# Third layer's experts: from every token through all eight to sorted tiles through one

## The diff under test

The router's flow also turns xn into rows and stores them in DRAM. `dispatch` takes the place of `top_two` and `turn_rows`: it sorts the 6400 assignments (two per padded node) by expert, pads each expert's to whole tiles of 128 slots (57 tiles at most) and derives, for every slot, the row to gather, the row to write, and for every tile its expert. `routed` gathers a tile's rows, turns them, runs the two layers with the matrices of the tile's expert, whose number is read into a register, and scatters the 128 result rows to DRAM; empty slots write to spare rows. A last flow reads both result rows of each node back, blends them by their weights, turns them and adds them to x. The first layer keeps the former way, under the new name `route_dense`.

```diff
+def tiles_of(count, experts):
+
+    return (count + experts * (P - 1)) // P
...
+def dispatch(kit, name, logits, experts, probs_weight, share, source, dest, owner):
...
+                act.wait_ge(high, 1)
+                nc.scalar.activation(marks[:, :, 0, :], hot_hi[:], ACT.Copy, scale=node_1[:, 0:1]).then_inc(marked_row, 1)
...
+            @block.tensor
+            def _(pe):
+                pe.wait_ge(chosen, 1)
+                flat = both[:].rearrange("p t e -> p (t e)")
+                nc.tensor.matmul(ps_in[:, 0:NT * E_], kit.later[:], flat, start=True, stop=True)
+                nc.tensor.matmul(ps_all[:, 0:NT * E_], kit.ones[:], flat, start=True, stop=True).then_inc(counted, 1)
+                pe.wait_ge(marked_row, 1)
+                pe.wait_ge(marked_tile, 1)
+                for k in range(KT):
+                    pe.wait_ge(low, k + 1)
+                    ins = nc.tensor.matmul(ps_map[:, 0:2 * HI], hot_lo[:, k, :], marks[:, k].rearrange("p j h -> p (j h)"),
+                                           start=k == 0, stop=k == KT - 1)
+                ins.then_inc(mapped, 1)
+
+            @block.vector
+            def _(dve):
+                link = Chain(dve, chain)
+                v = nc.vector
+                link(v.tensor_reduce(t[:], logits, X, ALU.max))
+                v.tensor_tensor(p[:], logits, bcast(t[:], E_, 2), ALU.subtract).then_inc(ready, 1)
...
+                for j in range(2):
+                    link(v.tensor_reduce(m[j][:], p[:], X, ALU.max))
+                    link(v.tensor_tensor(eq[:], p[:], bcast(m[j][:], E_, 2), ALU.is_equal))
+                    link(v.tensor_tensor(eq[:], eq[:], code[:], ALU.mult))
+                    link(v.tensor_reduce(t[:], eq[:], X, ALU.min))
+                    link(v.tensor_tensor(one[:, j], code[:], bcast(t[:], E_, 2), ALU.is_equal))
+                    if j == 0:
+                        link(v.scalar_tensor_tensor(out=p[:], in0=one[:, 0], scalar=-2.0, in1=p[:], op0=ALU.mult,
+                                                    op1=ALU.add))
+                v.tensor_tensor(both[:], one[:, 0], one[:, 1], ALU.add).then_inc(chosen, 1)
...
+                link(v.tensor_copy(all_e[:].rearrange("p e t -> p t e"), ps_all[:, 0:NT * E_].rearrange("p (t e) -> p t e", e=E_)))
+                link(v.tensor_tensor_scan(run[:].rearrange("p e t -> p (e t)"), gap[:].rearrange("p e t -> p (e t)"),
+                                          all_e[:].rearrange("p e t -> p (e t)"), 0.0, ALU.mult, ALU.add))
...
+                link(v.tensor_tensor(base[:], ps_in[:, 0:NT * E_].rearrange("p (t e) -> p t e", e=E_),
+                                     run[:].rearrange("p e t -> p t e"), ALU.add))
+                link(v.scalar_tensor_tensor(out=base[:], in0=bcast(first[:], NT, 1), scalar=float(P), in1=base[:],
+                                            op0=ALU.mult, op1=ALU.add))
+                link(v.tensor_tensor(spot[:], one[:], bcast(base[:], 2, 1), ALU.mult))
+                link(v.tensor_reduce(pos[:], spot[:].rearrange("p j t e -> p (j t) e"), X, ALU.add))
+                link(v.tensor_copy(pos_i[:], pos[:]))
+                link(v.tensor_single_scalar(pos_i[:], pos_i[:], 7, ALU.arith_shift_right))
+                link(v.tensor_copy(hi_f[:], pos_i[:]))
+                link(v.scalar_tensor_tensor(out=lo_f[:], in0=hi_f[:], scalar=-float(P), in1=pos[:], op0=ALU.mult, op1=ALU.add))
+                v.tensor_tensor(hot_hi[:], bcast(hi_f[:], HI, 2), bcast(kit.iota[:, 0:HI], KT, 1),
+                                ALU.is_equal).then_inc(high, 1)
+                dve.wait_ge(high, 1)
+                v.tensor_tensor(marks[:, :, 1, :], hot_hi[:], bcast(kit.tile_no[:, 0:KT], HI, 2),
+                                ALU.mult).then_inc(marked_tile, 1)
+                dve.wait_ge(marked_tile, 1)
+                for k in range(KT):
+                    v.tensor_scalar(hot_lo[:, k, :], iota_b[:], lo_f[:, k:k + 1], None, ALU.is_equal).then_inc(low, 1)
+
+                link(v.tensor_tensor(begun_[:], bcast(first[0:1, :], MT, 1), bcast(kit.tile_no[0:1, 0:MT], E_, 2), ALU.is_le))
+                link(v.tensor_reduce(owns[:], begun_[:], X, ALU.add))
+                link.note(v.tensor_scalar(owner, owns[:], -1.0, None, ALU.add))
...
+                link(v.tensor_copy(token[:], ps_map[:, 0:HI]))
+                link(v.scalar_tensor_tensor(out=full[:], in0=ps_map[:, HI:2 * HI], scalar=float(P), in1=token[:],
+                                            op0=ALU.mult, op1=ALU.add))
...
+                v.scalar_tensor_tensor(out=source, in0=token[:], scalar=-1.0, in1=empty[:], op0=ALU.add, op1=ALU.add)
+                v.scalar_tensor_tensor(out=dest, in0=full[:], scalar=-1.0, in1=spare[:], op0=ALU.add, op1=ALU.add)
...
+def routed(kit, name, tokens, result, weights, biases, last_bias, source, dest, owner, func, beside=None):
...
+    EX = weights[0].shape[1]
+    hid = len(weights) - 1
+    RING, OUT = 8, 4
+    LAG = 2 * hid + 1
+    BANKS = 2 if hid == 1 else 1
...
+        def owners(only):
...
+                    held[n] = nc.values_load_multi_w_load_instructions(
+                        owner[:, n * 8:min(n * 8 + 8, MT)], engines=[only], min_val=0, max_val=EX - 1,
+                        skip_runtime_bounds_check_because="a count of 1 to EX experts begun, less one")[1]
...
+            def _(pool):
+                for i in range(MT + RING):
+                    if i < MT:
+                        if i >= RING:
+                            pool.wait_ge(turned, i - RING + 1)
+                        pool.indirect_dma_start(got[:, i % RING, :], None, tokens, bass.IndirectOffsetOnAxis(
+                            source[:, i:i + 1], 0)).then_inc(arrived[i % RING], 16)
+                    j = i - RING
+                    if j >= 0:
+                        pool.wait_ge(rowed, j + 1)
+                        pool.indirect_dma_start(result, bass.IndirectOffsetOnAxis(dest[:, j:j + 1], 0),
+                                                rows[:, j % OUT, :], None).then_inc(scattered[j % OUT], 16)
...
+                def turn(j):
+                    pe.wait_ge(arrived[j % RING], 16 * (j // RING + 1))
+                    if j >= BANKS:
+                        pe.wait_ge(copied, j - BANKS + 1)
+                    for f in range(2):
+                        ins = nc.tensor.transpose(ps_t[:, j % BANKS, f * P:(f + 1) * P], got[:, j % RING, f * P:(f + 1) * P],
+                                                  kit.ident[:])
+                    ins.then_inc(turned, 1)
+
+                def layer(j, l):
+                    if l:
+                        pe.wait_ge(raised[l - 1], j + 1)
+                    else:
+                        pe.wait_ge(copied, j + 1)
+                    if j >= BANKS:
+                        pe.wait_ge(kept[l], j - BANKS + 1)
+                    src = hidden[l - 1] if l else got_t
+                    for f in range(2):
+                        ins = nc.tensor.matmul(ps_h[l][:, j % BANKS, 0:D], src[:, j % 2, f, :],
+                                               weights[l][:, ds(of(j), 1), f, :].squeeze(1), start=f == 0, stop=f == 1,
+                                               skip_group_check=True)
+                    ins.then_inc(made[l], 1)
+
+                def turn_hidden(j, l):
+                    pe.wait_ge(kept[l], j + 1)
+                    if j >= BANKS:
+                        pe.wait_ge(raised[l], j - BANKS + 1)
+                    for f in range(2):
+                        ins = nc.tensor.transpose(ps_ht[l][:, j % BANKS, f * P:(f + 1) * P], drawn[l][:, j % 2, f * P:(f + 1) * P],
+                                                  kit.ident[:])
+                    ins.then_inc(bent[l], 1)
+
+                def out(j):
+                    pe.wait_ge(raised[hid - 1], j + 1)
+                    if j >= BANKS:
+                        pe.wait_ge(rowed, j - BANKS + 1)
+                    for f in range(2):
+                        ins = nc.tensor.matmul(ps_o[:, j % BANKS, 0:D], hidden[hid - 1][:, j % 2, f, :],
+                                               weights[hid][:, ds(of(j), 1), f, :].squeeze(1), start=f == 0, stop=f == 1,
+                                               skip_group_check=True)
+                    ins.then_inc(result_made, 1)
+
+                for i in range(MT + LAG):
+                    if present(i):
+                        turn(i)
+                    for l in range(hid):
+                        if present(i - 1 - 2 * l):
+                            layer(i - 1 - 2 * l, l)
+                        if present(i - 2 - 2 * l):
+                            turn_hidden(i - 2 - 2 * l, l)
+                    if present(i - LAG):
+                        out(i - LAG)
+
+            @block.scalar
+            def _(act):
+                of = owners(mybir.EngineType.Activation)
+                for i in range(MT + LAG):
+                    for l in range(hid):
```

(262 more changed lines are left out.)

11 lines of the change are left out of this document (8 added, 3 removed).

## The program it belongs to

```python
logits = tokens.astype(jnp.float32) @ router_w.astype(jnp.float32).T
probs = jax.nn.softmax(logits, axis=-1)
rw, re = jax.lax.top_k(probs, TOP_K)          # TOP_K = 2
rw = rw / jnp.maximum(rw.sum(-1, keepdims=True), 1e-12)
combine = jnp.zeros((N, E), tokens.dtype).at[jnp.arange(N)[:, None], re].set(rw)
out = tokens
for e in range(E):                            # E = 8
    h = jax.nn.gelu(tokens @ w1[e] + b1[e], approximate=False)
    y = h @ w2[e] + b2[e]
    out = out + combine[:, e:e + 1] * y
return out
```

## Baseline

| What | Value |
|---|---|
| time, median of 3 runs | 6938.1 us (6935.31 to 6941.87) |
| span of the profiled execution | 7624.5 us |
| mean granted TensorE clock in it | 0.806 |
| TensorE matmuls busy | 5477.4 us, 72% |
| VectorE busy | 3788.4 us, 50% |
| ScalarE busy | 2917.8 us, 38% |
| GpSimd busy | 3185.7 us, 42% |

### Profiler output for the unedited kernel

The page is one execution under the profiler, slowest core; times in us unless marked ns, Lnnn a source line. Parts: engine busy times, 40 slices in busy tenths (PEclk is TensorE's granted clock), DMA queues, the critical chain, the costliest instruction groups (busy, mean ns, idle before and its releaser), DMA issues. The chain is left out here.

```text
span 7624.5 us, 84609 instructions
## 1 busy us (share of the span) xinstructions
PE 5477.4 (72%) x21806; PEld 3599.0 (47%) x21806; DVE 3788.4 (50%) x9408; ACT 2917.8 (38%) x8107; POOL 3185.7 (42%) x3157
## 2 busy tenths in 40 slices
PE   3434355667897788877885668899768876888767
PEld 2222233344554566654453444555555553555544
DVE  6676355552211699985344323412356674545601
ACT  4454177761222244420113333122256664555211
POOL 3747455535464366630016651200066624555111
PEclk9999766678898877778987779699856666787588
DMA  3424211110100455530013321110133333333223
GB/s 105 131 82 131 74 38 39 42 29 3 52 21 25 135 159 158 159 97 13 9 55 88 91 78 28 41 40 26 36 101 106 106 78 96 88 90 92 57 95 89
DMA packets 270909, 568.93 MB, mean 75 GB/s; under 512 B 86158, under 2 KB 137282, under 8 KB 264386
## 3 DMA queue, kind: packets, MB, share of 16 engines
q0 software_dynamic: 134496, 314.63, 16.4%
q1 hardware_dynamic: 136034, 249.90, 10.0%
HBM read 519.28 MB, written 45.00 MB: 74 GB/s over the span
## 5 line engine op out<-in xcount | busy, mean ns | idle before, releaser
L1296 POOL DMA_INDIRECT L_edges_rows<-scratch_L_kv,L_edges_index x416 | 481.9, 1158 | 353.3 <-PE L_edges_ps_sum L1572 236.3
L1296 POOL DMA_INDIRECT L3b_edges_rows<-scratch_L3b,L3b_edges_index x416 | 396.4, 953 | 506.5 <-PE L3b_edges_ps_sum L1572 300.2
L1296 POOL DMA_INDIRECT L3a_edges_rows<-scratch_L3a,L3a_edges_index x416 | 442.8, 1064 | 386.4 <-DMA L3a_edges_last<-order_dst_last 154.1
L504 POOL DMA_INDIRECT scratch_by_dst<-dst_record,dst_dest x400 | 447.0, 1117 | 339.3 <-issue 107.7
L1296 POOL DMA_INDIRECT L_edges_rows<-scratch_L,L_edges_index x416 | 410.0, 986 | 327.4 <-DVE L_edges_msg L1343 187.3
L523 POOL DMA_INDIRECT scratch_by_src<-src_record,src_dest x400 | 385.4, 964 | 329.9 <-issue 113.5
L681 POOL DMA_INDIRECT L_edges_rows<-scratch_L,L_edges_index x416 | 393.6, 946 | 308.4 <-PE L_edges_ps_sum L693 110.1
L3119 ACT ACTIVATE L_experts_hidden<-L_experts_ps_h,L_eb_sb 128x400 f32<-128x400 f32 x320 | 187.7, 593 | 619.5 <-PE L_experts_ps_h L3081 453.7
L3129 DVE TENSOR_TENSOR L_experts_gated_h<-L_experts_hidden,L_experts_share_rows 128x800 f32<-128x800 f32 x112 | 111.0, 992 | 620.1 <-ACT L_experts_hidden L3119 609.4
L1437 DVE TENSOR_TENSOR L_acc<-L_edges_ps_sum,L_acc 128x264 f32 (+1 forms) x832 | 359.8, 432 | 117.5 <-DVE L_acc L1437 58.0
L693 PE MATMUL L_edges_ps_sum<-L_edges_rows,L_edges_hot 128*128 128x256 f32 x832 | 269.0, 464 | 193.3 <-issue 92.2
(11 more groups left out here) (768 smaller groups left out, 12797.7 us busy)
## 6 DMA issues: line engine op xcount, KB each, us to landing
x<-scratch_dst_key_rows SPq DMA_DIRECT2D x50, 512.0 KB
x<-scratch_src_key_rows SPq DMA_DIRECT2D x50, 512.0 KB
L_experts_w<-in_L_w SPq DMA_DIRECT2D x16, 1024.0 KB
L_edges_rows<-scratch_L,L_edges_index POOLq DMA_INDIRECT x832
L_edges_lo_rows<-order_src_lo_rows SPq DMA_DIRECT2D x52, 256.0 KB
L3a_edges_lo_rows<-order_dst_lo_rows SPq DMA_DIRECT2D x52, 256.0 KB
L3b_edges_lo_rows<-order_dst_lo_rows SPq DMA_DIRECT2D x52, 256.0 KB
x<-scratch_dst_lo_rows SPq DMA_DIRECT2D x50, 256.0 KB
```

Source lines behind the costliest of these rows:

```text
L504: pool.indirect_dma_start(order["table"], bass.IndirectOffsetOnAxis(order["dest"][:, t:t + 1], 0), order["record"][:, t, :], None).then_in ...
L1296: pool.indirect_dma_start(rows[:, n % RING, k, 0:RW], None, row_table, bass.IndirectOffsetOnAxis(index[:, t:t + 1].bitcast(U32), 0)).then_ ...
```

## A guess before measuring

Matmul work on TensorE was taken to bound the 395 us expert stretch; routed stage 208, row storing 17, plan 42 and blend 40 sum to 307 us, saving 88: 6850 us, range 6785 to 6930.

## On the chip

Change in run time: -2.4%.

The kernel takes 6776.8 us (median of 4 runs, 6763.65 to 6785.04) against 6940.0 us: the ratio is 0.9763, with an interval of 0.9744 to 0.9782, and 163 us are gone.

The account below looks back on a forecast made before the run.

Parts of the forecast that it names:

- the direction: Whole kernel: faster, with chance 0.83, against 0.06 within 0.2% and 0.11 slower; 88 us saved.
- the price of a routed tile: Routed stage: 3.3 us per tile including small waits and register addresses; 57 tiles make 188 us, about 208 with filling and draining.
- filling and draining: Start and end of the routed stage: raises its 188 us for 57 tiles to about 208 us.
- What paces the stage: Routed stage, per tile: TensorE 2.6 us of products and turns; GpSimd's gather and scatter 2.5 us, almost as much.
- The blend: After the routed experts: turns and adds 25 tiles like the program's last stage, 40 us.
- Storing the rows: Norm and router flow: 50 more turns where TensorE is already full at clock 0.50, adding 17 us.
- The plan: Replaces the choice of experts and turning: put at 42 us against 35 us.
- The rival that did not come: Routed stage: waits leave TensorE at clock 0.50, 5.2 us a tile, stage 314 us, kernel 6956 us; slower given 0.11.

## Review

### Why the direction was right and the gain was larger than forecast

**The main cause of the outcome.** The dense experts were bound by TensorE's products, and the change takes some 70% of them away (57 tiles of 128 rows in place of eight times 3200 rows). With six of the eight experts left out of the dense kernel it was 262.1 us faster (0.9625 of the time), 5.46 us for each of 48 steps; that is about what the removed work was worth. Of it 163.2 us arrive. The rest goes into the routed stage, which takes 157.3 us where two dense experts take 101 (56 us), into the blend (27 us), into a plan that is 11 us longer than the choice and turning that it replaces, and into storing the rows (6 us): 100 us, and 262 less 100 is 162. The added rows and the whole plan were also timed alone, beside the old choice, turning and experts: 40.6 us more than the kernel before.

**The step that failed: the price of a routed tile.** The prediction found 2.6 us of TensorE work and 2.5 us of GpSimd work per tile, and then took 3.3 us, adding 0.7 us for small waits between the engines and for addresses read from registers, and about 20 us for filling and draining. The stage was put at 208 us and took 157.3. The tiles came every 2.51 us, and a further 56 tiles cost 144.3 us in the timed runs, 2.58 us each, so there was nothing to add. Filling and draining was sized well: 157.3 us less the 140.4 from the first tile to the last leaves 17. The engines work on different tiles at the same time, with up to eight gathers ahead, so here only the slowest engine's own sum counts; the waits of the others lie inside it. GpSimd's transfers and its gaps of issue make 143.1 of the 153.0 us from its first gather to the end of its last scatter. Reading the expert from registers, priced by fixing the expert in the program with plain loads in place of the gathers, cost about 5 us over the whole stage, nearly all of it before the first result. The stage accounts for 51 of the 75 us by which the gain was underrated.

**What paces the stage was half right.** GpSimd's 2.5 us was called almost as much as TensorE's 2.6; in fact GpSimd is first. Its gather and scatter follow each other at 1.28 us each, 2.57 us a tile, and in the whole stage, once begun, it waits for other engines and landings less than 10 us. VectorE did wait 49.0 us for scatters to land, as only four tiles of result rows are kept, but GpSimd itself lost no more than those 10 us. With the gather replaced by a plain load of fixed rows the tiles came every 2.20 us in place of 2.51 and the kernel took 6759.8 us; TensorE was then busy 119.3 of 120 us. With one product fewer per tile and both indirect transfers kept, the spacing went only to 2.46 us. TensorE alone thus goes at 2.2 us a tile or a little less, under the 2.6 us that the added busy times of the fourth layer's experts had given: such groups overlap in time, and in the routed stage itself they add up to 2.9 us a tile where TensorE was busy for 2.4. That the 2.6 us lies so near the measured 2.51 is luck, as another engine sets it.

**The blend: 40 us forecast, 27.0 measured.** It was sized by the program's last stage, whose gathers come 1.26 us apart. The blend reads its rows in order with plain loads, which moved 243 GB/s, and a tile's turns started every (4570.3-4552.7)/49 x 2 = 0.72 us. The turns were the same 0.42 us; the mis-sized term was the row supply. This is read from the trace; no run varied the blend.

**Storing the rows: 17 us forecast, 6 measured.** That TensorE was busy throughout the flow was taken to mean that 50 more turns lengthen it by their own duration. Busy went from 91.3 of 97 us to 92.6 of 103 us with 49 more records. The new turns were busy for 16.0 us, about as priced, but they did not come on top: the flow's other products were busy for 92.1 us in place of 99.0, at a granted clock of 0.57 in place of 0.53, and the groups overlap more, as all of them add up to 108.6 us after and 99.9 us before. Why the clock was higher is open.

**The plan: 42 us forecast, 34.4 measured**, but the work it replaced was 23.4 us and not 35, as the stretch used for that also held the end of the norm and the first 7 us of the dense experts. All that is replaced took 387.4 us and not the forecast's 395, so this error and the plan's cancel.

**The rival that did not come.** The forecast's way to a slower kernel was that waits keep TensorE at 1.2 GHz, which it priced at 5.2 us a tile and 314 us for the stage. No run shows that price. The granted clock was 0.50 in the plan and 0.57 in the first 12.5 us of the stage, and 1.00 (2.4 GHz) in the 130 us after that, with TensorE busy 120.8 of them.

GpSimd's record of an indirect transfer is not the transfer: its busy time ends after 0.97 us, while the gathered rows land 2.7 to 2.9 us after the issue, and the pace is set by the former and the 0.30 us behind it. The Trainium skill says so in "Perfetto Trace Analysis", section "DMA Instruction — SWDGE (GPSIMD)": the profiler's end there is when the descriptors are written, not when the data has moved. The trace agrees, with 0.97 us against 2.8 us.

VectorE did not slow the writing of these transfers: it was busy 59.3 of 130 us in the stage, and the 57 gathers took 942 to 973 ns, the 57 scatters 965 to 1001. The Trainium skill, "SBUF — State Buffer", section "SBUF: two separate sides", warns that some VectorE operations, such as a float32 copy from SBUF to SBUF, lock GpSimd out of writing descriptors. VectorE's work here reads its tiles from the matmul accumulators, and no run here shows such a lock.

### What to carry to other kernels

Price a pipelined stage by the largest sum of any one engine per tile and do not add the others' waits to it; take an engine's sum from its busy time in a stretch, as its groups overlap (2.9 us a tile added up, 2.4 in the stretch); count the issuing engine of the transfers as one of these engines, at its issue gap and not at its busy time alone (1.28 us, not 0.97). Before routing work to a subset, time the same subset in the dense form: it tells what the removed work is worth (262 us here) and what the routing gives back (100 us). Size a supply of rows by how they are fetched: gathers came every 1.26 us, plain loads kept up with 0.72 us a tile.

### What the runs showed of the hardware that was not expected

- An indirect transfer of 128 rows of 1 KB holds GpSimd for 0.97 us (gather) or 0.99 us (scatter), and 0.30 us pass before the next even when nothing is awaited, so in the routed stage one came every 1.28 us.
- Addresses read from registers hardly slow the tiles (a result every 2.13 against 2.12 us, with plain loads in place of the gathers), but they delay the stage's first result by 4.5 us (10.7 against 6.2 us after the first copy).
- A flow in which TensorE showed as busy 94% (91.3 of 97 us, clock 0.53) took 49 more matmul records for 6 us and 1.4 us of busy time (clock 0.57): the new records' 16.0 us were nearly made up by shorter and more overlapping others, so a busy share near full did not mean that there was no room.
